# Rows normalised in three groups inside the last projection, and the feed-forward net's first quarter by node chunks

### What is the reference?

```python
# inside _cross_mha, o being the attention's output of 1250 x 512
return o @ out_w.T + out_b              # the projection, "co" in the kernel
...
x = x + fused
h2 = _ln(x, norm_mlp_w, norm_mlp_b)
x = x + (jax.nn.gelu(h2 @ mlp_w1.T + mlp_b1, approximate=False) @ mlp_w2.T + mlp_b2)
return x
...
# around the block: x = x + _L0_ffn_ref(_layernorm(x)); the x of the sum is x1 in the kernel
```

### Which lines change?

- GpSimd, not VectorE, adds the projection's bias to page 5, row tile by row tile, at the start of the last attention's stage; the bias has a place of its own (`rowc`, over the node numbers and masks) and is loaded when the projection before has begun.
- The projection's ten tiles are written out. VectorE evicts a row tile, takes its statistics, and normalises in three groups: rows 0 to 3, 4 to 7, 8 and 9, each group with its own square root on ScalarE.
- TensorE transposes group by group (four tiles for each group), the first group's between the projection's tiles 6 and 8.
- `up0` goes by node chunks, four feature tiles for each chunk, and starts when the first chunk's four low halves are there.
- VectorE adds x1 and the last bias row by row, between the low halves of `up0` and `up1`; ScalarE waits for `xs_done` only before `up2`.

```diff
+        rowc = node_id[:, 0:2 * D].bitcast(F32)
...
             load_weights(at["cv"], at["co"], pick)
+            sp.wait_ge(f_mm, F_TILES["to"][0] + 1)
+            sp.dma_start(rowc, a["rowv"][ROW["cout"]:ROW["cout"] + 1, :].to_broadcast([P, D])).then_inc(rowc_ld, 16)
+            load_weights(at["co"], at["up0"], pick)
...
             split_weights(at["ck"], at["co"])
+            pool.wait_ge(back, 32)
+            pool.wait_ge(rowc_ld, 16)
+            for j in range(NT):
+                pool.tensor_tensor(rows(5)[:, j, :], rows(5)[:, j, :], rowc, ALU.add).then_inc(y_add, 1)
             probability_lows(ATT[2], range(at["co"], at["up0"]))
...
-            t_gemm("co", [(of(4), "co")], attention_over(2) + [(w_split, SPLIT_AT["co"])])
-
-            f_transpose("h2", 3, [(ln_out, 2)])
-            for i in range(4):
-                f_gemm(f"up{i}", [(f"up{i}", 6)], [(f_lo, f_split("h2")), (w_split, SPLIT_AT[f"up{i}"])])
...
+            def turn_final(x):
+
+                c, k = x // KD, x % KD
+                first, end = X_TILES[c]
+                pe.wait_ge(h_rows, end)
+                if x >= 3:
+                    pe.wait_ge(h_hi, x - 2)
+                for j in range(first, end):
+                    mm = pe.transpose(bank[5 + x % 3][:, (j - first) * P:(j - first + 1) * P],
+                                      final_rows(j)[:, k * 128:(k + 1) * 128], ident[0:P, 0:P])
+                mm.then_inc(h_tr, 1)
...
+            for j in range(7):
+                out_tile(j)
+            turn_final(0)
+            turn_final(1)
+            out_tile(7)
+            turn_final(2)
+            turn_final(3)
+            out_tile(8)
+            out_tile(9)
+            pe.wait_ge(w_split, SPLIT_AT["up0"])
+            up_tile(0)
+            up_tile(1)
+            for x in range(KD, 2 * KD):
+                turn_final(x)
+            up_tile(2)
+            up_tile(3)
+            for x in range(2 * KD, 3 * KD):
+                turn_final(x)
+            for m in range(KD, 3 * KD):
+                up_tile(m)
+            for i in range(1, 4):
+                f_gemm(f"up{i}", [(f"up{i}", 6)], [(w_split, SPLIT_AT[f"up{i}"])])
...
+            final_sd(0)
+            for x in range(KD):
+                final_tile(x)
+            final_sd(1)
+            final_sd(2)
+            up_tile(0)
+            up_tile(1)
+            for x in range(KD, 2 * KD):
+                final_tile(x)
+            up_tile(2)
+            up_tile(3)
+            for x in range(2 * KD, 3 * KD):
+                final_tile(x)
+            for m in range(KD, 3 * KD):
+                up_tile(m)
+            for m in range(1, 4):
+                if m == 2:
+                    act.wait_ge(xs_done, 1)
...
-            dve.wait_ge(back, 32)
+            dve.wait_ge(y_add, NT)
...
+            out_rows_of(0)
+            for j in range(1, 4):
+                out_rows_of(j)
+                out_stats(j - 1)
+            final_moments(0, out_stats(3))
+            out_rows_of(4)
+            final_norm(0)
+            out_stats(4)
+            for j in (5, 6):
+                out_rows_of(j)
+                out_stats(j)
+            final_low(0)
+            final_low(1)
+            out_rows_of(7)
+            final_moments(1, out_stats(7))
+            final_low(2)
+            final_low(3)
+            out_rows_of(8)
+            out_stats(8)
+            final_norm(1)
+            out_rows_of(9)
+            final_moments(2, out_stats(9))
+            final_norm(2)
+            up_low(0)
+            up_low(1)
+            for x in range(KD, 2 * KD):
+                final_low(x)
+            up_low(2)
+            up_low(3)
+            for x in range(2 * KD, 3 * KD):
+                final_low(x)
+            dve.wait_ge(back_x1, 16)
+            dve.wait_ge(h_rows, NT)
+            for m in range(KD, 3 * KD):
+                up_low(m)
+                plus_x1(m - KD)
...
```

More of the change, by code:

```diff
@@ L153, in split, with final_rows @@
             return page[p][:, 0:KD * N].bitcast(F16).rearrange("p (s k n) -> p s k n", s=2, k=KD)
+        def final_rows(j):
+            p, at = (3, j * D) if j < 4 else (3, 2 * N + (j - 4) * D) if j < 9 else (1, 2 * N)
+            return page[p][0:P, at:at + D]
         def exps32(x, v, w):
@@ L291, in program @@
         o_st = sem("o_st")
-        y_st = sem("y_st")
-        co_stats = sem("co_stats")
+        rowc_ld = sem("rowc_ld")
+        y_add = sem("y_add")
+        h_rows = sem("h_rows")
+        h_tr = sem("h_tr")
+        h_hi = sem("h_hi")
+        h_lo = sem("h_lo")
+        xs_add = sem("xs_add")
         F_TILES, T_TILES, LOWS = {}, {}, {}
@@ L306, in program @@
                 ("ck", "F", KD * NC, 1), ("cv", "T", NT, 0),
-                ("co", "T", NT, 0), ("h2", "F", KD * NC, 1),
+                ("co", "T", NT, 0),
                 ("up0", "F", KD * NC, 1), ("up1", "F", KD * NC, 1), ("up2", "F", KD * NC, 1),
@@ L497, in program @@
         block = ctx.enter_context(nc.Block())
+        LN_DONE = 2
         X_TILES = [(n0 // P, (n0 + w) // P) for n0, w in CH]
@@ L602, in _ @@
             sp.dma_start(rowb[:], a["svrow"][bass.ds(ps, 1), :].to_broadcast([P, D])).then_inc(row_ld, 16)
-            at = {name: CHUNKS.index((UNIT[name], 0)) for name in ("cq", "tv", "ck", "cv", "up0", "up1")}
+            at = {name: CHUNKS.index((UNIT[name], 0)) for name in ("cq", "tv", "ck", "cv", "co", "up0")}
             load_weights(split_s, at["cq"], pick)
@@ L614, in _ @@
             sp.dma_start(rowb[:], a["rowv"][ROW["cv"]:ROW["cv"] + 1, :].to_broadcast([P, D])).then_inc(row_ld, 16)
-            load_weights(at["cv"], at["up0"], pick)
+            load_weights(at["cv"], at["co"], pick)
+            sp.wait_ge(f_mm, F_TILES["to"][0] + 1)
+            sp.dma_start(rowc, a["rowv"][ROW["cout"]:ROW["cout"] + 1, :].to_broadcast([P, D])).then_inc(rowc_ld, 16)
+            load_weights(at["co"], at["up0"], pick)
             attention_operands(2)
             sp.wait_ge(t_ev, t_read("cv"))
-            sp.dma_start(rowb[:], a["rowv"][ROW["cout"]:ROW["cout"] + 1, :].to_broadcast([P, D])).then_inc(row_ld, 16)
-            load_weights(at["up0"], at["up1"], pick)
-            sp.wait_ge(y_st, 1)
             sp.dma_start(rowb[:], a["rowv"][ROW["m2"]:ROW["m2"] + 1, :].to_broadcast([P, D])).then_inc(row_ld, 16)
-            load_weights(at["up1"], len(CHUNKS), pick)
+            load_weights(at["up0"], len(CHUNKS), pick)
             for j in range(NT):
@@ L1134, in _, with out_tile @@
             attention(2, ATT[2], 4)
-            t_gemm("co", [(of(4), "co")], attention_over(2) + [(w_split, SPLIT_AT["co"])])
-            f_transpose("h2", 3, [(ln_out, 2)])
-            for i in range(4):
-                f_gemm(f"up{i}", [(f"up{i}", 6)], [(f_lo, f_split("h2")), (w_split, SPLIT_AT[f"up{i}"])])
+            for s, v in attention_over(2) + [(w_split, SPLIT_AT["co"])]:
+                pe.wait_ge(s, v)
+            def out_tile(j):
+                pe.wait_ge(t_ev, T_TILES["co"][0] + j + 1)
+                for k in range(KD):
+                    for m, (s, r) in enumerate(((0, 0), (0, 1), (1, 0))):
+                        mm = pe.matmul(bank[3 + j % 2][0:P, :], split(4)[:, s, k, j * P:(j + 1) * P],
+                                       slot("co")[:, r, k, :], start=(k == 0 and m == 0), stop=(k == KD - 1 and m == 2))
+                mm.then_inc(t_mm, 1)
@@ new lines, in up_tile @@
+            def up_tile(m):
+                c, i = m // KD, m % KD
+                n0, w = CH[c]
+                pe.wait_ge(f_act, F_TILES["up0"][0] + m + 1)
+                pe.wait_ge(h_lo, (c + 1) * KD)
+                for k in range(KD):
+                    for s, r in ((0, 0), (0, 1), (1, 0)):
+                        mm = pe.matmul(bank[m % 3][:, 0:w], slot("up0")[:, s, k, i * 128:(i + 1) * 128],
+                                       split(6)[:, r, k, n0:n0 + w], start=(k == 0 and s == 0 and r == 0),
+                                       stop=(k == KD - 1 and s == 1))
+                mm.then_inc(f_mm, 1)
@@ L1367, in _, with final_sd @@
             act.dma_start(page[2][0:P, 0:NT * D], x1_d).then_inc(back_x1, 16)
[L1369 to L1375, removed]
+            def final_sd(c):
+                first, end = X_TILES[c]
+                act.wait_ge(ln_var, LN_DONE + c + 1)
+                act.activation(rstd[:, first:end], rstd[:, first:end], ACT.Sqrt).then_inc(ln_sd, 1)
@@ new lines, in final_tile @@
+            def final_tile(x):
+                c, k = x // KD, x % KD
+                n0, w = CH[c]
+                act.wait_ge(h_tr, x + 1)
+                if x >= 2:
+                    act.wait_ge(h_lo, x - 1)
+                act.activation(rowst[:, x % 2, 0:w], bank[5 + x % 3][:, 0:w], ACT.Identity, bias=vcol("nm_b", k),
+                               scale=vcol("nm_w", k))
+                act.activation(split(6)[:, 0, k, n0:n0 + w], bank[5 + x % 3][:, 0:w], ACT.Identity, bias=vcol("nm_b", k),
```

(66 more changed lines are left out.)

### What does the profiler show before the change?

The page is one execution under the profiler, slowest core; times in us unless marked ns, Lnnn a source line. Parts: engine busy times, 40 slices in busy tenths (PEclk is TensorE's granted clock), DMA queues, the critical chain, the costliest instruction groups (busy, mean ns, idle before and its releaser), DMA issues.

```text
span 1961.8 us, 43286 instructions
## 1 busy us (share of the span) xinstructions
PE 1717.7 (88%) x14784; PEld 1134.4 (58%) x14784; DVE 1120.2 (57%) x1836; ACT 828.0 (42%) x1473; POOL 992.5 (51%) x1061
## 2 busy tenths in 40 slices
PE   3799999989995798999999988888889999669998
PEld 2366666635554455667664656664466677335565
DVE  6556666540048456888853557764578887773200
ACT  2233333232110634667664345552266677055300
POOL 5666666461300332888973027772068887584000
PEclk9799999989996599999999999999999999869999
DMA  4566666510000421122111013223021221320000
GB/s 114 140 176 172 176 177 173 136 49 22 22 0 36 175 58 34 35 47 54 45 48 50 20 36 74 60 74 129 26 55 28 55 48 35 117 70 22 0 26 26
DMA packets 79615, 139.26 MB, mean 71 GB/s; under 512 B 31192, under 2 KB 37114, under 8 KB 78695
## 3 DMA queue, kind: packets, MB, share of 16 engines
q1 hardware_dynamic: 40810, 76.66, 15.4%
q0 software_dynamic: 35840, 41.15, 7.9%
q10 hardware_dynamic: 2800, 19.20, 2.6%
HBM read 93.16 MB, written 12.80 MB: 54 GB/s over the span
## 4 chain that ended last, share of the span: by engine, by line
PE 70%; DVE 15%; DMA 5%; issue 4%; ACT 2%; SPq 2%; POOL 1%; DVEq 0%; ACTq 0%; POOLq 0%
PE twin L748 17%; PE twin L1002 8%; PE twin L776 7%; DVE mxs L1716 6%; PE twin L826 6%; PE twin L1030 6%; PE twin L970 5%; PE twin L849 4%; PE twin L832 4%; PE twin L942 3%; PE twin L1095 3%; PE twin L896 3%; DMA pages<-pages 3%; DVE pages L1708 2%; SPq L544 2%
## 5 line engine op out<-in xcount | busy, mean ns | idle before, releaser
L1716 DVE TENSOR_REDUCE mxs<-twin 125x1 f32<-125x500 f32 (+2 forms) x544 | 328.8, 640 | 94.5 <-PE twin L970 93.7
L748 PE MATMUL twin<-pages,slots 128*128 128x500 f16 (+1 forms) x1872 | 344.5, 347 | 29.1 <-DVE pages L1422 6.9
L1002 PE MATMUL twin<-pages 128*125 128x500 f16 (+7 forms) x1312 | 317.4, 340 | 41.7 <-DVE pages L1708 35.5
L748 PEld LDWEIGHTS twin<-pages,slots 128*128 x1872 | 185.4, 99 | 188.5 <-issue 48.1
L717 POOL TENSOR_TENSOR pages<-scratch,pages 125x500 f16<-125x500 f32 (+1 forms) x237 | 265.5, 1127 | 18.3 <-ACT pages L1306 3.8
L688 POOL DMA_INDIRECT pages<-proj_d,turns x160 | 198.8, 1242 | 110.0 <-PE twin L832 58.2
L1422 DVE TENSOR_TENSOR pages<-scratch,pages 128x500 f32 (+1 forms) x156 | 115.9, 751 | 206.4 <-ACT pages L1152 202.9
L715 POOL CAST pages<-scratch 125x500 f16<-125x500 f32 x181 | 108.9, 601 | 241.8 <-ACT scratch L1301 241.7
L668 POOL TENSOR_SCALAR stage<-stage 128x512 f32<-128x512 f32 x113 | 83.2, 737 | 281.7 <-DMA stage<-in_spinT 154.2
L970 PE MATMUL twin<-pages 128*125 128x500 f16 (+3 forms) x624 | 179.1, 346 | 36.7 <-DMA pages<-pages 18.1
L1218 ACT ACTIVATE pages<-twin 125x1024 f16<-125x1024 f32 x80 | 81.9, 1024 | 204.7 <-PE twin L832 204.7
(11 more groups left out here) (200 smaller groups left out, 2721.0 us busy)
## 6 DMA issues: line engine op xcount, KB each, us to landing
pages<-pages SPq DMA_DIRECT2D x144, 156.2 KB, 2.9
pages<-in_eaT SPq DMA_DIRECT2D x40, 250.0 KB, 5.1
stage<-in_m1T SPq DMA_DIRECT2D x16, 256.0 KB, 3.1
stage<-in_m2T SPq DMA_DIRECT2D x16, 256.0 KB, 2.6
pages<-pages SPq DMA_DIRECT2D x12, 317.4 KB
turns<-pages SPq DMA_DIRECT2D x12, 317.4 KB
stage<-in_wihT SPq DMA_DIRECT2D x12, 256.0 KB, 2.7
stage<-in_whhT SPq DMA_DIRECT2D x12, 256.0 KB, 2.7
```

What stands on the lines that cost most here:

```text
L748: mm = pe.matmul(bank[c][:, 0:w], slot(u)[:, s, k, bass.ds(i * 128, 128)], split(xp)[:, r, k, n0:n0 + w], start=(m == 0), stop=(m == len(t ...
L1002: mm = pe.matmul(o, l, r, start=(m == 0), stop=(m == len(todo) - 1), skip_group_check=True)
L1716: dve.tensor_reduce(mxs[:, par, t:t + len(pieces), k0 // 500], b[0:P, 0:len(pieces) * w].rearrange("p (a n) -> p a n", a=len(pieces)), AX. ...
```

### How long did it take before?

| what | before |
|---|---|
| time, median of 3 | 1959.14 us (1957.15 to 1960.04) |
| profiled execution: its own time, its span | 1963.68 us, 1961.8 us |
| busy share: TensorE, VectorE, ScalarE, GpSimd | 88%, 57%, 42%, 51% |
| mean granted TensorE clock | 0.95 of full |
| chain that ended last, by engine | PE 70%, DVE 15%, DMA 5%, issue 4%, ACT 2% |

### Did it help?

Run time went down by 1.5%.

The changed kernel took 1930.97 us (median of 4, 1925.53 to 1934.80) against 1958.14 us for the kernel before in the same session (median of 4, 1957.04 to 1960.04): 27.2 us less, ratio 0.9854, 95% interval [0.9828, 0.9879], which lies wholly below 1. The profiled execution has a span of 1932.9 us, 28.9 less than the 1961.8 before.

What follows compares the result with a forecast made beforehand. VectorE's order was taken to bound the 81.1 us stretch behind the last attention, TensorE what follows; with 49.3 us remaining there, 32 us less took 1959 to about 1927 us, range 1919 to 1941.

Steps and rivals of the forecast that it cites:

- a sum of 32 us less: From the last projection's start to three tiles into the net: 49.3 us would remain instead of 81.1.
- VectorE's serial work ahead of the net: Behind the last attention, bias additions, normalisations and x1 additions alternate with TensorE in an 81.1 us chain; none should stay.
- The normalisation of the first rows under the projection: Normalisations of the first two groups run under the projection's matmuls; nine of ten had taken 8.46 us on the chain.
- ten bias additions (10.34 us) leave the path: Before the projection's first eviction: GpSimd takes VectorE's additions into an earlier stage, removing 10.34 us from the chain.
- x1 and the last bias hide under matmuls: Ahead of the net: additions of x1 (5.79 us) and the last bias (11.79 us) move under matmuls, off the chain.
- 49.3 us of remaining work: Projection to three net tiles: 28.2 us projection matmuls, 6.6 net matmuls, 7 transposes, 7.5 stalls.
- two stalls: Eighth projection tile waiting for VectorE, and second and third group's transposes waiting for ScalarE: 7.5 us for both, an estimate.
- the one at the eighth projection tile: The projection's eighth tile waits for VectorE, which has just normalised four rows, some 3.8 us.
- the row of before: The earlier profile's 22.58 us for the projection's last 96 matmuls, giving 235 ns each and 28.2 us for 120.

### Why was the prediction right?

The forecast was 1927 us, between 1919 and 1941, from a sum of 32 us less; measured were 1930.97 us, 27.2 less. Mechanism and direction were right. That the size came so near is in part luck: the stretch that the change rebuilds gave 36.4 us, 4.4 more than forecast, and the next one took 7.0 back, which the forecast did not have. (The stretch runs from the last projection's first matmul to the end of `up0`, the feed-forward net's first quarter; the next one holds `up1` to `up3`.)

- **The main cause, as forecast: VectorE's serial work ahead of the net came off the chain, and of its parts tried alone the twenty row additions of x1 and the last bias weighed most.** With them back in front of the first Gelu the changed kernel took 1945.15 us, 14.2 more; moved alone in the kernel before, they brought 10.8 us (1948.06 against 1958.85), of the 27.2 of the whole change. Both differences are clear of noise. The normalisation of the first rows under the projection is worth less in the sum: with the three groups normalised and transposed only behind the projection the time was 1935.47 us, 4.5 more, which the intervals do not tell from nothing, though the stretch grew by 11.3 us.
- **The step that ten bias additions (10.34 us) leave the path: true in its place, not visible in the sum.** With VectorE adding the bias again, TensorE's third projection tile waited 7.35 us and the stretch grew by 8.4 us, yet the whole took 1929.25 us, no more than the changed kernel: `up1` to `up3` were 6.8 us shorter. With GpSimd held back until `up1` was done, so that there was nothing left to take up, the same edit made the stretch 11.8 us longer and the time 6 to 9 us (1934.08 against 1925.17 by the medians; less by the ratios of the two sessions).
- **The step that x1 and the last bias hide under matmuls: half right.** They left the place where they stopped everything, but the prediction laid them under TensorE's work and did not count VectorE's own. In `up1` VectorE needed 6.89 us for a feature tile (128 of a quarter's 512 hidden features: three low halves, which are the float16 remainders, and three additions), TensorE 6.4 (36 matmuls at 177 ns), and VectorE was late already from `up0`. TensorE did not wait in `up1`; but ScalarE does not begin `up2` before the last addition, which ended some 9 us after TensorE's last matmul of `up1`, and so TensorE stood 4.63 us after 36 matmuls of `up2`. Behind this wait its granted clock was 0.50 of full for nearly 4 us, which cost some 2.2 more (252 matmuls at 186 ns instead of 177). `up1` to `up3` took 85.4 us instead of 78.4: this is the term that was missing.
- **Why VectorE was so slow: GpSimd.** In this stretch it splits the last product's weights almost without a pause (33.48 us busy of 36). With that work put off until `up1` was done, an addition took 0.68 us instead of 1.26 to 1.31, `up1` to `up3` took 78.6 us, and the time was 1925.17 us, 5.8 less by the medians. The weights' transfers were put off with it, but they are not the cause: where GpSimd was idle and the DMA 0.17 busy an addition took 0.68 us, where GpSimd worked and the DMA was still, 1.09 to 1.63. The three lines below are of the changed kernel's timeline of all engines (POOL is GpSimd; DVE is VectorE, here with an addition). The delay goes both ways: GpSimd's casts took 0.87 to 0.89 us on average in this stretch, and 0.61 at 1771.96 us, when VectorE was idle.

```profile
1749.01 1.20 POOL L688 TENSOR_TENSOR pages<-stage,pages 128x512 f16<-128x512 f32 x1
1749.12 1.64 DVE L1986 TENSOR_TENSOR pages<-pages,rowb 125x512 f32<-125x512 f32 x1
1750.29 0.94 POOL L680 TENSOR_SCALAR stage<-stage 128x512 f32<-128x512 f32 x1
```

  The Trainium skill, "SBUF — State Buffer", section "Who interferes with whom", says that a VectorE instruction with two inputs in SBUF contends with a GpSimd instruction that reads SBUF. The runs agree: these additions have two such inputs, and take 0.68 us beside an idle GpSimd and up to 1.64 beside a busy one. They show the delay, not what lies behind it.
- **The 49.3 us of remaining work were a little too much.** The forecast counted from 1669.70 us to a point three tiles into the net; there the changed kernel needed some 47 us (an estimate: 66.1 us to the end of `up0` less 108 matmuls at 177 ns). The projection's matmuls ran at 218 ns (18.34 us for 84), not 235, and the transposes took 5.8 us in all, not 7. For two stalls 7.5 us were allowed; the one at the eighth projection tile did not occur, and the transposes of the second and third group alone waited 5.43 and 1.69 us for ScalarE, 7.1 together, so that the allowance fits by luck. Behind the 5.43 us the granted clock was 0.50, and 24 matmuls took 7.82 us instead of 5.23. The rest of the surplus lay in the kernel before: its last 108 matmuls of `up0` took 21.8 us, 2.7 more than at 177 ns, behind a wait of 6.51 us.
- **The sum:** 36.4 gained, 7.0 given back, 29.4 between the projection's start and the last product; the spans differ by 28.9. What stays open is the share of the net's start by node chunks, which was not run alone. The shares do not add up in any case: 23.8, 11.3 and 8.4 us of stretch come from undoing three parts one at a time, 43.5 against 36.4 gained.

### What carries over to other kernels?

When an addition is moved from an engine's idle path to "under the matmuls", add up what that engine then has to do for each tile, at the durations that it shows beside its neighbour, and compare it with the matmuls' time; a hidden operation that takes 0.68 us alone and 1.3 beside GpSimd is not hidden any more. And undoing a part alone can show nothing although its wait is there in full: if a later stage has a second bound (here VectorE beside GpSimd in `up1`), a delay ahead of it can be taken up, so read the stretch's length in the trace as well as the whole time, or lift the second bound first. And look for what waits for the last of the hidden operations: here TensorE ran through `up1` and was stopped one stage later.

### What did the runs show of the hardware?

TensorE's granted clock stood at 0.50 of full, the lower of its two levels (1.2 and 2.4 GHz), behind waits such as that of 6.51 us in the kernel before and that of 4.63 us in the changed one. The view by stretches (stretch, length, busy time of TensorE, its weight loads, VectorE, ScalarE and GpSimd, then granted clock, DMA share, GB/s), first of the kernel before:

```profile
1681.00:1706.00 25.00, 22.57 (x96) 13.78 (x96) 12.17 (x20) 0.00 (x0) 9.71 (x13) 0.93 0.44 129
1706.00:1751.00 45.00, 18.49 (x77) 11.08 (x78) 41.06 (x47) 17.54 (x29) 42.05 (x39) 0.64 0.27 76
1750.80:1753.00 2.20, 2.17 (x6) 0.92 (x7) 1.94 (x3) 1.74 (x4) 2.05 (x3) 0.50 0.28 44
```

Then of the changed kernel:

```profile
1669.00:1698.00 29.00, 27.89 (x138) 18.21 (x139) 18.92 (x39) 7.45 (x12) 16.15 (x20) 1.00 0.41 147
1737.00:1773.00 36.00, 31.56 (x180) 17.22 (x177) 34.42 (x31) 15.17 (x29) 33.48 (x33) 0.97 0.23 66
1773.20:1775.00 1.80, 1.80 (x5) 0.79 (x6) 1.58 (x2) 1.69 (x4) 1.65 (x3) 0.50 0.00 0
```

Before, TensorE had waited 4.13 us when the projection's last 96 matmuls began, and the mean clock of that stretch was 0.93; over the 45 us in which TensorE was idle for most of the time it was 0.64. In the changed kernel's profile the projection ran at 1.00. I had priced its matmuls by the row of before, and so carried a slowed clock into a stretch that no longer has that idle time. It is not always so: with the bias on VectorE and GpSimd held back, the projection's first 24 matmuls took 7.08 us, as before, and with the bias on VectorE alone 5.39. The row of 1737 to 1773 us also holds the new bound: VectorE and GpSimd are both busy for nearly all of the 36 us, TensorE for 31.56.
